# Rope attention with each head in its own band of 32 partitions

## The diff under test

Each head has a band of 32 partitions to itself, j at 32 j, with its 24 rows of high and low parts and, for K, a 25th row of -1 (for Q a 0, to which the maximum is added). A score is then a product of 24 rows, a transposed score one of 25 rows, for one head each, 128 columns wide. There are no masked copies. A unit takes two neighbouring bands (x = 0 and 1) of four groups; the two bands write different banks. The maxima of two units are turned together by four transposes of 128 x 128, and VectorE adds the result to a copy of Q (`q_cur`), where ScalarE copied it before. That is placed ahead of the next scores; the exponentials and the weighing follow three and four rounds after the scores, where they were one and two after. The writes to `turned` go in three parts (two of the high part, one of the low), the reads in four of 25 partitions. The low parts are made on GpSimd for t = 4 to 7. The rows of Wout are permuted to the new order of the heads. In the grouped attention of layer 1, the outputs are copied, split and waited for by quarters in place of halves, and GpSimd's norm stands ahead of its split.

```diff
-        turned = nc.dram_tensor("turned", [8, P, 2, H], F32, kind="Internal").ap()
+        turned = nc.dram_tensor("turned", [8, 4 * GL, ROWS, H], F32, kind="Internal").ap()
...
                 def score(w_):
                     b, c, v = unit(w_)
-                    pe.wait_ge(km, w_ + 1)
                     wait_from_1(pe, at_mx, w_)
-                    for g in range(2):
-                        mm = pe.matmul(PS[:, g, :], q_aug[0:96, GL * c + 2 * v + g, b * S:b * S + S],
-                                       k_msk[0:96, w_ % 4, g].rearrange("p j t -> p (j t)"), start=True, stop=True)
+                    for g in range(GL):
+                        for x in range(2):
+                            rows = head_rows(v, x, 3 * HD)
+                            mm = pe.matmul(PS[:, x, g * S:g * S + S], q_aug[rows, GL * c + g, b * S:b * S + S],
+                                           K_all[rows, GL * c + g, b * S:b * S + S], start=True, stop=True)
                     mm.then_inc(lg_mm, 1)
...
+                def max_turn(n):
+                    pe.wait_ge(at_mx, 2 * n + 2)
+                    wait_from_1(pe, mt_ok, n)
+                    for g in range(GL):
+                        tr = pe.transpose(PS[:, 7, g * P:g * P + P], row_max[:, n % 2, g, :], ident[:])
                     tr.then_inc(mt_mm, 1)
...
-                    for g in range(2):
-                        wait_from_1(pe, at_exp, 2 * w_ - 1 + g)
-                        for j in range(4):
-                            mm = pe.matmul(PS[:, 2 + g, j * P:j * P + P], k_msk[0:100, w_ % 4, g, j, :],
-                                           q_aug[0:100, GL * c + 2 * v + g, b * S:b * S + S], start=True, stop=True)
-                        mm.then_inc(st_mm, 1)
+                    pe.wait_ge(mt_ok, w_ // 2 + 1)
+                    wait_from_1(pe, at_exp, 2 * w_)
+                    for g in range(GL):
+                        for x in range(2):
+                            rows = head_rows(v, x, ROWS)
+                            mm = pe.matmul(PS[:, 2 + x, g * S:g * S + S], K_all[rows, GL * c + g, b * S:b * S + S],
+                                           q_cur[rows, w_ // 2 % 2, g, :], start=True, stop=True)
+                            if g == GL - 1:
+                                mm.then_inc(st_mm, 1)
...
+                    if i % 2 == 0 and 2 <= i <= UNITS:
+                        max_turn(n0 + i // 2 - 1)
                     if i < UNITS:
                         score(w0 + i)
-                    if i >= 1:
-                        max_turn(w0 + i - 1)
-                    if i >= 2:
-                        weigh(w0 + i - 2)
...
+                    if 3 <= i < UNITS + 3:
+                        score_t(w0 + i - 3)
...
+                    if i >= 4:
+                        weigh(w0 + i - 4)
...
+                def with_maxima(n):
+                    b, c, v = unit(2 * n)
+                    dve.wait_ge(mt_mm, n + 1)
+                    wait_from_1(dve, st_mm, 4 * n - 4)
+                    dve.tensor_tensor(q_cur[:, n % 2], PS[:, 7, :].rearrange("p (g t) -> p g t", g=GL),
+                                      f32(q_aug[:, GL * c:GL * c + GL, b * S:b * S + S]), ALU.add).then_inc(mt_ok, 1)
...
-                for i in range(3, UNITS):
-                    masked(UNITS * a + i)
```

More of the change, by code:

```diff
@@ L48 @@
 MASKED = 1e30
+ROWS = 3 * HD + 1
 TWO_PI_INV = 0.15915494309189535
@@ L102, in build @@
         turn_t = sb("turn_t", [P, 2, B, HD])
-        turns = sb("turns", [P, 2, B, HD])
         pos8 = sb("pos8", [P, B, HD])
@@ L117, in build @@
         ctx_raw = h_tok[:, 0:4, :].rearrange("p a b -> p (a b)")
-        RSZ = 8 * T + 4 * 1024 + 2 * RW
-        FSZ = 25984
+        RSZ = 8 * T + 1024 + 2 * RW
+        FSZ = 21080
+        with nc.sbuf_tensor("BF", [P, 8 * T], F32) as between_ropes:
+            BF = between_ropes
+        BR = sb("BR", [P, 8 * T], F32R)
         AR = sb("AR", [P, RSZ], F32R)
@@ L137, in build @@
         q_aug = r(8 * T).rearrange("p (g t) -> p g t", g=8)
-        k_msk = r(4 * 1024).rearrange("p (n g j t) -> p n g j t", n=4, g=2, j=4)
+        rw_raw = BF[:, 8 * T - RW:8 * T]
+        q_aug_now = r(2 * GL * S)
+        q_cur = q_aug_now.rearrange("p (s g t) -> p s g t", s=2, g=GL)
+        row_const = q_aug_now[:, 0:H]
+        K_all = BR[:].rearrange("p (g t) -> p g t", g=8)
         rw_hi_t, rw_lo_t = r(RW), r(RW)
+        gqa_in = BF
         f = carve(AF)
         pT = f(2048).rearrange("p (v h t) -> p v h t", v=2, h=8)
[L142 to L146, removed]
+        rot_f = f(4 * T)
+        rot = rot_f.bitcast(F32R).rearrange("p (n s t) -> p n s t", n=4, s=2)
+        by_head = rot_f[:, 0:2 * T].rearrange("p (x b g d) -> p x b g d", x=2, b=B, d=HD)
+        turns = rot_f[:, 2 * T:2 * T + 2 * B * HD].rearrange("p (x b d) -> p x b d", x=2, b=B)
         v9 = f(B * HEADS * 9 + 32)
@@ L195, in build @@
         f = carve(AF)
-        l_raw = f(2 * LW).rearrange("p (s n) -> p s n", s=2)
+        l_raw = gqa_in[:, 0:2 * LW].rearrange("p (s n) -> p s n", s=2)
         lq_t = f(2 * T).rearrange("p (h t) -> p h t", h=2)
@@ L206, in build @@
         l_rc = f(16).rearrange("p (u b) -> p u b", u=2)
-        mask8 = f(T // 4).bitcast(U8)
+        mask8 = gqa_in[:, 2 * LW + 2 * FW:2 * LW + 2 * FW + T // 4].bitcast(U8)
         mbias = f(T).rearrange("p (b k) -> p b k", b=B)
-        qw_in = f(2 * FW).rearrange("p (s n) -> p s n", s=2)
+        qw_in = gqa_in[:, 2 * LW:2 * LW + 2 * FW].rearrange("p (s n) -> p s n", s=2)
         qw_a = f(2 * FW).rearrange("p (s n) -> p s n", s=2)
@@ L232, in build @@
         k_in, q_in = ([[sem(f"{n}{i}{j}") for j in range(2)] for i in range(2)] for n in ("k_in", "q_in"))
-        k_one, km, lg_mm, at_mx, mt_mm, mt_ok, st_mm, at_exp, at_av = (
-            sem(n) for n in ("k_one", "km", "lg_mm", "at_mx", "mt_mm", "mt_ok", "st_mm", "at_exp", "at_av"))
+        s_one, s_row, s_clear, lg_mm, at_mx, mt_mm, mt_ok, st_mm, at_exp, at_av = (
+            sem(n) for n in ("s_one", "s_row", "s_clear", "lg_mm", "at_mx", "mt_mm", "mt_ok", "st_mm", "at_exp", "at_av"))
         o_ev, o_bk, o_rc, a_ok, at_z, a_hi, a_lo, op_mm = (
@@ L263, in half, with quarter @@
             return slice(u * H, (u + 1) * H)
+        def quarter(x):
+            return slice(x * 2 * S, (x + 1) * 2 * S)
         def wait_x(eng, p, u):
@@ L294, in unit, with head_rows @@
             return 4 * u + b, c, v
+        def head_rows(v, x, rows):
+            at = 32 * (2 * v + x)
+            return slice(at, at + rows)
         def group(n):
@@ L388, in _ @@
             sp.dma_start(rw_raw[:, 7 * D:RW], rope_w[0][:, 7 * D:RW]).then_inc(rw_in, 16)
+            sp.wait_ge(s_row, 1)
+            for t in range(8):
+                at = 0 if rot_place(t)[0] == "k" else 32
+                sp.dma_start(turned[t, :, ROWS - 1, :], f32(row_const[at:at + 4 * GL, :])).then_inc(s_one, 16)
             sp.dma_start(bias_o[:], rope_b.rearrange("l p k -> p l k")).then_inc(s_late, 16)
@@ L401, in rope_moves, with write_hi, write_lo @@
                     rope_weights(p)
-                def write(t):
+                def write_hi(t):
+                    sp.wait_ge(rp_hi, 8 * a + t + 1)
+                    for s in (0, 2 if rot_place(t)[0] == "k" else 1):
+                        sp.dma_start(turned[t, :, HD * s:HD * s + HD, :], f32(rot[:, t % 4, 0])
+                                     ).then_inc(rp_wr[t % 2], 16)
+                def write_lo(t):
                     low, n = low_parts(t)
+                    s = 1 if rot_place(t)[0] == "k" else 2
@@ L405, in write @@
                     sp.wait_ge(low, 4 * a + n)
-                    sp.dma_start(turned[t], f32(rot[:, t % 4])).then_inc(rp_wr[t % 2], 16)
+                    sp.dma_start(turned[t, :, HD * s:HD * s + HD, :], f32(rot[:, t % 4, 1])
+                                 ).then_inc(rp_wr[t % 2], 16)
                 def read(t):
                     side, u, m = rot_place(t)
-                    dst, arrived, parts = (K_all, k_in, (0, 0, 1)) if side == "k" else (f32(q_aug), q_in, (0, 1, 0))
-                    sp.wait_ge(rp_wr[t % 2], 16 * (4 * a + t // 2 + 1))
@@ L412, in read @@
[L412 to L417, removed]
+                    if t == 0:
+                        sp.wait_ge(s_one, 8 * 16)
+                    if t == 2:
+                        sp.wait_ge(s_clear, 1)
+                    dst, arrived = (K_all, k_in) if side == "k" else (q_aug, q_in)
@@ L418, in rope_moves @@
+                    sp.wait_ge(rp_wr[t % 2], 48 * (4 * a + t // 2 + 1))
+                    for j in range(4):
+                        sp.dma_start(f32(dst[32 * j:32 * j + ROWS, GL * m:GL * m + GL, half(u)]),
+                                     turned[t].rearrange("(g j) r t -> j r g t", j=4)[j]).then_inc(arrived[u][m], 16)
+                write_hi(0)
+                write_lo(0)
+                write_hi(1)
                 read(0)
-                write(1)
-                write(2)
```

(176 more changed lines are left out.)

17 lines of the change are left out of this document (3 added, 14 removed).

## The program it belongs to

```python
h = layernorm(x)
q = rope(h @ Wq, pos)              # 8 x 128 x 32 heads x 8
k = rope(ctx @ Wkv[:, :256], pos)
v = ctx @ Wkv[:, 256:]
s = einsum("bqhd,bkhd->bhqk", q, k) * 8 ** -0.5
x = x + einsum("bhqk,bkhd->bqhd", softmax(s), v).reshape(8, 128, 256) @ Wout + bout
```

## Where the time went without the edit

| | us |
|---|---|
| median of the runs | 1284.23 |
| the profiled execution | 1288.41 |
| its span | 1286.6 |
| TensorE busy | 1126.5 (88%) |
| VectorE busy | 705.0 (55%) |
| ScalarE busy | 569.3 (44%) |
| GpSimd busy | 662.7 (52%) |
| TensorE's share of the chain that ended last | 72% |
| the masked copies, 96 instructions on GpSimd | 184.3 |
| the row maxima, 96 on VectorE | 117.5 |
| the transposed scores, 768 on TensorE | 105.7 |
| the scores, 192 on TensorE | 66.3 |

### Profiler output for the unedited kernel

One profiled execution on the slowest core, in us unless ns is written; L12 is line 12 of the kernel. 1 busy time (PEld: TensorE's weight loads), 2 busy tenths in 40 slices (PEclk: granted clock), 3 DMA queues, 4 the chain that ended last, 5 costly groups with the idle time before them and its releaser, 6 DMA issues.

```text
span 1286.6 us, 19489 instructions
## 1 busy us (share of the span) xinstructions
PE 1126.5 (88%) x7164; PEld 905.4 (70%) x7164; DVE 705.0 (55%) x1156; ACT 569.3 (44%) x1032; POOL 662.7 (52%) x453
## 2 busy tenths in 40 slices
PE   3799989999789999965887699989879989999997
PEld 3577758888677888754775567767657766888886
DVE  3566543333458787787896655544546564233323
ACT  4367543333344344322222457643346754333333
POOL 1577224666334445433787567414267722666664
PEclk8899989999989999986898999989999999999999
DMA  3740013444201110010000550031073011333332
GB/s 94 197 132 2 19 43 86 115 114 114 90 21 44 55 33 33 13 37 0 1 1 1 151 162 16 2 95 41 17 205 108 2 34 48 115 108 106 107 107 78
DMA packets 42025, 88.32 MB, mean 69 GB/s; under 512 B 6976, under 2 KB 14144, under 8 KB 41696
## 3 DMA queue, kind: packets, MB, share of 16 engines
q1 hardware_dynamic: 41952, 87.33, 23.4%
HBM read 73.55 MB, written 13.76 MB: 68 GB/s over the span
## 4 chain that ended last, share of the span: by engine, by line
PE 72%; DVE 15%; POOL 5%; ACT 4%; issue 2%; DMA 0%; POOLq 0%; SPq 0%; DVEq 0%; ACTq 0%
PE PS L371 16%; PE PS L373 15%; PE PS L372 15%; PE PS L1129 7%; PE PS L1142 4%; PE PS L1112 3%; PE PS L1394 2%; PE PS L1150 2%; PE PS L1120 2%; DVE AF L340 1%; POOL AR L538 1%; POOL AF L523 1%; PE PS L1367 1%; DVE AR L1755 1%; DVE AF L341 1%
## 5 line engine op out<-in xcount | busy, mean ns | idle before, releaser
L371 PE MATMUL PS<-h_hi_t,AR 128*128 128x512 f32 x560 | 223.9, 400 | 18.0 <-ACT AF L767 11.7
L372 PE MATMUL PS<-h_lo_t,AR 128*128 128x512 f32 x560 | 221.3, 395 | 0.0
L373 PE MATMUL PS<-h_hi_t,AR 128*128 128x512 f32 x560 | 221.0, 395 | 0.0
L574 POOL TENSOR_TENSOR AR<-AF,AR 128x256 fp32r<-128x256 f32 (+1 forms) x122 | 129.2, 1060 | 177.3 <-ACT AR L839 145.7
L1732 DVE TENSOR_TENSOR AF<-AF,PS 128x512 f32<-128x512 f32 x98 | 67.4, 688 | 268.4 <-ACT AF L854 267.9
L538 POOL TENSOR_TENSOR AR<-AF,col 96x1024 fp32r<-96x1024 f32 x96 | 184.3, 1921 | 54.4 <-PE PS L1129 54.4
L581 POOL TENSOR_TENSOR AF<-AF 128x512 f32<-128x512 f32 x78 | 129.7, 1663 | 133.9 <-DVE AF L1732 124.2
L854 ACT ACTIVATE AF<-PS 128x512 f32<-128x512 f32 x106 | 63.6, 600 | 256.1 <-PE PS L373 256.1
L1595 DVE TENSOR_REDUCE AF<-PS 128x8 f32<-128x1024 f32 x96 | 117.5, 1224 | 88.2 <-PE PS L1112 88.1
L371 PEld LDWEIGHTS PS<-h_hi_t,AR 128*128 128x128 f32 x560 | 107.1, 191 | 44.5 <-ACT AF L767 13.0
L371 PE MATMUL PS<-AR 128*128 128x512 f32 x308 | 127.4, 414 | 7.6 <-POOL AR L574 4.9
(11 more groups left out here) (214 smaller groups left out, 2076.0 us busy)
## 6 DMA issues: line engine op xcount, KB each, us to landing
AF<-in_ffn_w SPq DMA_DIRECT2D x53, 256.0 KB, 4.1
AF<-cw_tab SPq DMA_DIRECT2D x52, 256.0 KB, 3.9
turned<-AF SPq DMA_DIRECT2D x24, 512.0 KB, 4.8
AF<-turned SPq DMA_DIRECT2D x36, 256.0 KB, 4.4
AR<-turned SPq DMA_DIRECT2D x36, 256.0 KB, 4.5
AF<-in_ffn_w SPq DMA_DIRECT2D x53, 128.0 KB, 2.0
AF<-in_gqa_w SPq DMA_DIRECT2D x8, 640.0 KB, 4.7
AF<-in_ffn_w SPq DMA_DIRECT2D x8, 384.0 KB, 3.1
```

The costliest lines, as they stand in the source:

```text
L371: pe.matmul(dst, wh, mh, start=start and i == 0, stop=False)
L372: pe.matmul(dst, wh, ml, start=False, stop=False)
L373: last = pe.matmul(dst, wl, mh, start=False, stop=stop and i == len(sides) - 1)
L574: pool.tensor_tensor(w_lo_t[:, s, part], src, f32(w_hi_t[:, s, part]), ALU.subtract).then_inc(lo, 1)
```

## On the chip

The edit cost 11.0% of the run time.

The changed kernel takes 1429.0 us (median of four runs, 1421.13 to 1433.59) against 1285.7 us for the kernel before: a ratio of 1.1098, with an interval of 1.1033 to 1.1162. It is slower by 11%, where I had forecast about 3% faster. The profiled execution took 1421.13 us.

A forecast was written before the change was run, and what follows sets the result against it. TensorE was taken to limit the three rope loops, then the ring of scores and maxima; about 28 us from 96 units and 6 us from earlier starts, partly taken back, gave about 1250 us, range 1212 to 1300.

The forecast's parts named there:

- The step that failed: Rope attention loops: transposed scores fall to about 0.48 us, scores stay near 0.5, so TensorE does a unit in about 2.0 us.
- the ring: Rope loops, one-buffer score banks: score 0.5, latency about 0.15, maximum 1.22 us in sequence, giving 2.1 to 2.3 us a unit.
- The beginning of the loops: Ahead of the rope loops: masking leaves GpSimd (4.17 us in the chain), each loop begins perhaps 2 us earlier, 6 us.
- heavier transfers: Expected to take back some of the 6 us from earlier loop starts; no size given.
- Three more rounds of the loop at its end: Drain rounds of the rope loops, expected to take back some of the gain; no size given.
- Bands of rows do overlap: Rope loops: products in neighbouring bands of 32 partitions assumed to overlap in pairs, transposed scores falling from 0.95 to about 0.48 us.
- forecast gain of 0.6 us a pair: Rope loops: the ring gives 0.3 us less a unit than now; over 96 units, about 28 us.
- The finer steps of the grouped attention: Grouped attention: finer steps were to add a little to the gain; no size given.
- The way to slower that I named: Bands don't overlap, sixteen products cost 0.12 us each, a unit grows about 0.3 us, time about 1306 us; slower overall 0.19.

## Review

### Why the prediction was wrong

**The main cause: the clock.** I added the durations of TensorE's products as they were at full clock, and did not ask whether the new products would keep that clock. They did not. In the loops of all three rope layers the granted clock falls to 0.50 after the first few units, with TensorE busy 90.00 of 90.00 us in the first, and a pair of units (16 heads of one batch element) takes 7.67 us in place of 5.2. That the few rows do it is shown from both sides. With rows 0 to 31 alone in the products of the kernel before, all else the same, its loops fell to 0.50 and it took 1502.95 us in place of 1287.35. With all 128 rows in the products of the changed kernel, its clock in the loop was 1.00 and it took 1363.1 us in place of 1429.0, although no score could overlap another any more. The step that failed is the one that put a unit at about 2.0 us for TensorE and 2.1 to 2.3 us for the ring (score, maximum, next score): both are sums at a clock that the change itself took away, and the unit measured 3.8 us, half of the 7.67. Why products of few rows lose the clock, and what decides it where short and full-height products are mixed, stays open.

The Trainium skill, in "TensorE: Matmul & The Clock Gate", section "What's actually happening", says that the clock is set "based on how busy the PE has been recently"; by that rule the loop would be at full clock. The trace does not agree, if busy is read as the profile counts it: 90.00 of 90.00 us, at 0.50.

**How much of the loss is the clock.** When one full-height product of 512 columns was added in every second unit, the first loop of one execution ran at full clock. Put against the changed kernel, the stretch from the fifth score to the end of that attention (the statistics of the feed-forward part) fell from 122.6 us (average of three) to 84.9. Three times that difference is about 113 us, of the 142.1 us that the three rope attentions lost (392.1 to 534.2); it is an estimate from one loop, the added products not taken off. The remaining 29 us are two other terms, both of which I had seen and sized wrongly, or with the wrong sign.

**The beginning of the loops: a gain of 6 us forecast, 19.4 us lost.** I expected each loop to begin 2 us earlier, since GpSimd's masked copies of K (4.17 us in the chain of waits before) are gone. But now the first score waits for transfers. The chain of waits of the kernel after, in order of time (start, duration, what), before the first loop:

```profile
39.96 5.17 DMA turned<-AF
...
46.33 12.20 DMA AR<-turned
58.66 1.12 PE PS L1116 x8
```

The masking went off the chain, and a write and a read of memory of 17.4 us together stand there in its place; the first score begins 4.9, 11.5 and 7.9 us later after the statistics of the layer's normalization than before, in the three layers. Part of that is absorbed ahead of the fifth unit. I had "heavier transfers" in the text, with no number. What the first scores need of K and of Q is now read in four pieces of 200 KB each, where it was three of 256 KB: hardly more bytes. What changed is the rate, as a window of each kernel ahead of the first loop shows, in which such reads are under way (before, then after; the last two numbers are the share of the DMA engines and GB/s):

```profile
46.30:51.00 4.70, 2.20 (x13) 1.96 (x11) 4.19 (x6) 1.66 (x2) 3.96 (x4) 0.77 1.08 226
54.00:58.00 4.00, 0.00 (x0) 0.00 (x0) 0.31 (x2) 0.44 (x2) 0.00 (x0) 0.74 0.33 127
```

At 127 GB/s in place of 226, K's and Q's pieces (1.64 MB) need some 13 us in place of 7 (1.57 MB), an estimate from these rates. What made the reads slow, their 25 partitions or the new order in memory, was not tried.

**The end of the loops.** Three more rounds of the loop at its end "take back some", I wrote. At full clock, in the loop with one added product in every second unit, the stretch behind the last score took 15.51 us in place of 11.47: 4.0 us for each layer, 12 us in all. At half clock it took 22.4 us.

**What held.** Bands of rows do overlap, as I had assumed: at full clock eight products of 24 rows in two bands took 0.60 us (110.28 to 110.88), where I had put 0.48 to 0.5, and eight of 128 rows 0.92; and where scores and transposed scores of different bands stand next to each other, sixteen took 0.76 us (113.45 to 114.21). The ring of scores and maxima is there too: at full clock TensorE waits for the maxima before every second score. Even so a pair took 5.16 us with the added product, hardly less than the 5.2 of before, and the fifth to the last score 69.40 us against 70.2. About 0.4 us of a pair are the added product (111.29 to 111.70), so something near the forecast gain of 0.6 us a pair may be there without it; that can't be shown, since without it the clock falls. The finer steps of the grouped attention "add a little", I wrote: its part of layer 1 became 6.8 us shorter; that the quarters did it was not tried alone.

**The way to slower that I named** was that bands don't overlap, with 1306 us. They do, and the time is well beyond that. I had weighed the products' number and overlap, and nothing else that their shape could change.

The Trainium skill, in "TensorE: Matmul & The Clock Gate", section "Why this matters for your kernels", advises to slice small products to separate groups of 32 rows so that they run at the same time. The trace agrees with the overlap (0.60 against 0.92 us for eight); of what it does to the clock, 0.50 in the loops here, the section says nothing.

### What to carry to other kernels

Before products are cut to fewer rows, look at what else keeps TensorE's clock up in that stretch: here a packing that makes eight products a third shorter at full clock made the loop over 40% longer, because it took the full clock away. A sum of TensorE's durations is only good at the clock at which they were read; price the change at both levels, and read the granted clock of the stretch first when the result comes. And when a step on another engine is taken out ahead of a loop, look what ends the wait next: here it was the reads of K and Q, of about the same size as before but at 127 GB/s in place of 226.

### What the runs showed of the hardware that was not expected

- TensorE's granted clock can stay at its lower level, 0.50, for 90 us of a loop in which the engine is never idle (90 to 180 us). In the changed kernel it had been at 1.00 from 68 to 78 us, while and after full-height products of 512 columns ran (62.32 to 67.10 and 70.83 to 73.86 us), and fell at about 79.8 us, when only short, column-packed and turning products had followed.
- The same loop can run at either level in one execution: 5.16 and 8.10 us for the same pair of units in different layers, with one full-height product in every second unit. With two in each unit the three loops of one execution were at 1.00 (1362.18 us), though another execution took 1406.54 at a mean clock of 0.906; with one in each unit the executions took 1426.87 to 1474.00 us, and the profiled one had its loops at 0.50. More full-height work did not always mean more clock.
- With 96 and 100 rows, in the kernel before with every row maximum taken twice, the clock came back: it was 0.55 early in the loop (75 to 90 us), and 1.00 from 90 to 150 us, with TensorE waiting 7.96 of those 60 us. So waits of that size did not keep the clock down where the products were tall.
- Column-packed weighing products with all 128 rows (16 in each unit, in every kernel here) and the turns of 128 x 128 did not hold the clock at 1.00 in the changed kernel's loops, where they ran beside the short products.
